# Three banks and three buffers for the early norms at the end of a keep-choice attention layer

### What does this kernel compute?

```python
def _layernorm(x, axis=-1, eps=1e-05):
    m = jnp.mean(x, axis=axis, keepdims=True)
    v = jnp.var(x, axis=axis, keepdims=True)
    return (x - m) / jnp.sqrt(v + eps)

def _L0_attn_b_ref(x, w_attn, w_proj):        # 16 heads of 8
    ...
    scores = jnp.where(causal[None, None], scores, -jnp.inf)
    attn_weights = jax.nn.softmax(scores, axis=-1)
    mean_importance = attn_weights.mean(axis=2)
    mean_importance = mean_importance.at[:, :, -RECENCY:].set(1.0)
    _, idx = jax.lax.top_k(mean_importance, k_keep)
    ...
    s2 = jnp.einsum('bhqd,bhkd->bhqk', q, K_keep) * inv_sqrt_d
    a2 = jax.nn.softmax(s2, axis=-1)
    out = jnp.einsum('bhqk,bhkd->bhqd', a2, V_keep)
    out = out.transpose(0, 2, 1, 3).reshape(B, T, C)
    return out @ w_proj.T

x = x + _L0_ffn_ref(_layernorm(x, axis=-1), ...)                  # layer 1
x = x + _L0_attn_b_ref(_layernorm(x, axis=-1), ...)               # layer 2
x = x + _L0_ffn_ref(_layernorm(x, axis=-1), ...)                  # layer 3
```

### Which lines change?

The norm of the tail gets three banks of `ring` (0 to 2) where it had one, and a buffer for each of the three batches: two of the key stacks, those of batches 0 and 1, are viewed as float32, one for the kept and the squared values, the other for the diagonals and the small own matrices. The norms' start in the tail is 3 steps apart where it was 8. The square on ScalarE comes one step earlier, in the step of its centring; keep and eps come one step earlier too; var, diag, spread and scale keep their distance from the centring.

```diff
-                 given=None, aside=None):
+                 given=None, aside=None, stored=None):
...
+        elif stored:
+            self.kept, self.squares, self.diags, self.own = stored
+            self.smalls = L.sb(key + "_small", [P, self.sets, 2, TT])
...
-        nx = NextNorm(L, ring[:, 0, :], buffers=(rest[:, 0:1, :], rest[:, 1, :], fold[:, :, :]))
+        old, older = (stacks[1][:, :, :, :].rearrange("p i t n -> p (i t) n").bitcast(F32).rearrange("p (n a) c -> p n (a c)", a=2),
+                      stacks[0][:, :, :, :].rearrange("p i t n -> p (i t) n").bitcast(F32).rearrange("p (n a) c -> p n (a c)", a=2))
+        nx = NextNorm(L, *(ring[:, b, :] for b in range(3)), wide=True,
+                      stored=(older[:, 0:3, :], older[:, 3:6, :], old[:, 0:3, :].rearrange("p n (t c) -> p n t c", t=TT),
+                              old[:, 3:6, 0:P]))
...
-            b, r = divmod(x - SLOTS - 2 - later, 8)
+            b, r = divmod(x - SLOTS - 2 - later, 3)
...
-                    if normed(x, 1) is not None:
-                        nx.square(act, normed(x, 1))
+                    if normed(x, 0) is not None:
+                        nx.square(act, normed(x, 0))
...
-                    if normed(x, 2) is not None:
-                        nx.keep(dve, normed(x, 2))
-                    if normed(x, 4) is not None:
-                        nx.eps(dve, normed(x, 4))
+                    if normed(x, 1) is not None:
+                        nx.keep(dve, normed(x, 1))
+                    if normed(x, 3) is not None:
+                        nx.eps(dve, normed(x, 3))
```

### What did one profiled run look like?

The page is one execution under the profiler, slowest core; times in us unless marked ns, Lnnn a source line. Parts: engine busy times, 40 slices in busy tenths (PEclk is TensorE's granted clock), DMA queues, the critical chain, the costliest instruction groups (busy, mean ns, idle before and its releaser), DMA issues. The chain is left out here.

```text
span 2552.1 us, 30191 instructions
## 1 busy us (share of the span) xinstructions
PE 2184.8 (86%) x9808; PEld 884.1 (35%) x9808; DVE 1695.6 (66%) x2460; ACT 1232.1 (48%) x2471; POOL 705.5 (28%) x666
## 2 busy tenths in 40 slices
PE   8999998977569989977987789978889988878877
PEld 2232333422112324344333334333334436533333
DVE  5666675578777745554483754589984447569995
ACT  4556563158548753221363454266645422246653
POOL 1111111042211110121101010079870023049881
PEclk9999999979879989997888999999999999999999
DMA  4000000011000002000000000032210000012220
GB/s 166 1 1 1 1 1 1 6 43 41 12 2 1 1 6 94 1 1 1 1 1 1 1 0 1 1 105 96 83 50 1 0 1 2 1 72 93 95 75 17
DMA packets 25050, 68.65 MB, mean 27 GB/s; under 512 B 3584, under 2 KB 9792, under 8 KB 24128
## 3 DMA queue, kind: packets, MB, share of 16 engines
q1 hardware_dynamic: 24272, 66.23, 7.6%
q10 hardware_dynamic: 624, 0.49, 0.1%
HBM read 58.78 MB, written 1.57 MB: 24 GB/s over the span
## 5 line engine op out<-in xcount | busy, mean ns | idle before, releaser
L3918 POOL TENSOR_TENSOR l_drive<-l_du,l_bsb 128x1024 f32<-128x1024 f32 x126 | 296.3, 2372 | 41.3 <-DVE l_du L3819 26.3
L3670 DVE TENSOR_TENSOR_SCAN l_state<-l_decay,l_drive 128x1024 f32<-128x1024 f32 x128 | 289.9, 2278 | 9.9 <-ACT l_decay L3611 9.3
L3500 PE MATMUL l_py<-l_state,w_const 128*128 128x512 f32 x512 | 255.2, 624 | 41.9 <-DVE l_state L3678 30.1
L244 POOL TENSOR_TENSOR l_nx_small<-l_nx_small,w_norm 128x4 f32<-128x4 f32 x50 | 52.4, 1048 | 820.3 <-DVE l_nx_small L237 820.3
L406 ACT ACTIVATE l_probs<-l_psp,l_stats 128x512 f32<-128x512 f32 x256 | 172.9, 682 | 147.3 <-DVE l_stats L416 147.3
L3611 ACT ACTIVATE l_decay<-l_delta,l_a 128x511 f32<-128x511 f32 x256 | 164.9, 680 | 122.6 <-DVE l_state L3670 122.4
L1409 DVE TENSOR_REDUCE l_tops<-l_ring 128x2 f32<-128x1024 f32 x128 | 151.5, 1220 | 45.1 <-PE l_ring L1400 44.7
L414 DVE TENSOR_REDUCE l_stats<-l_psp 128x2 f32<-128x1024 f32 x128 | 156.1, 1220 | 29.3 <-PE l_psp L366 28.9
L867 DVE SCALAR_TENSOR_TENSOR l_product<-l_psu,w_gated,l_first 128x512 f32<-128x512 f32 x104 | 78.0, 750 | 131.0 <-ACT l_first L841 130.6
L1481 ACT ACTIVATE l_shared<-l_ring 128x512 f32<-128x512 f32 x256 | 138.9, 598 | 45.6 <-PE l_ring L1471 45.5
L3500 PEld LDWEIGHTS l_py<-l_state,w_const 128*128 128x128 f32 x512 | 99.4, 198 | 154.3 <-issue 87.2
(11 more groups left out here) (654 smaller groups left out, 4255.3 us busy)
## 6 DMA issues: line engine op xcount, KB each, us to landing
l_bsb<-l_rows SPq DMA_DIRECT2D x64, 512.0 KB, 3.6
l_csb<-l_rows SPq DMA_DIRECT2D x32, 256.0 KB, 3.2
w_gated<-in_gated SPq DMA_DIRECT2D x1, 3297.5 KB, 10.7
w_mha<-in_mha SPq DMA_DIRECT2D x1, 2568.5 KB, 11.7
w_ssm<-in_ssm SPq DMA_DIRECT2D x2, 1171.0 KB, 14.7
l_stack<-l_v SPq DMA_DIRECT2D x48, 48.0 KB
w_moe<-in_moe SPq DMA_DIRECT2D x1, 2248.0 KB, 18.7
l_stack<-keep_parts SPq DMA_DIRECT2D x24, 48.0 KB
```

The lines of the kernel that those rows point to most:

```text
L3500: mm = pe.matmul(py[:, t, :], eye, state[:, k % STATES, t, :], start=False, stop=k % NS == NS - 1, skip_group_check=True)
L3670: dve.tensor_tensor_scan(state[:, k % STATES, :, :].rearrange("p t s -> p (t s)"), decay[:, k % 2, :, :].rearrange("p t s -> p (t s)"), dr ...
L3918: pool.tensor_tensor(drive[:, k % RING, :, :], du[:, :, :], bsb[:, k // 2 % RING, k % 2, :].unsqueeze(1).to_broadcast([P, CT, S]), ALU.mult)\
```

### How fast was the old version?

| | before |
|---|---|
| time, median of 3 runs | 2553.66 us (2551.21 to 2557.35) |
| the profiled execution's own time | 2553.89 us |
| its span | 2552.1 us |
| PE busy | 2184.8 us (86%) |
| DVE busy | 1695.6 us (66%) |
| ACT busy | 1232.1 us (48%) |
| POOL busy | 705.5 us (28%) |
| first norm's centring, in the tail of layer 2 | from 920.61 us |
| third norm's scale ends | 953.77 us |
| residual of the last batch ends | 955.40 us |
| first matmul of layer 3 | from 956.13 us |

### What was predicted before the run?

One closing chain, from softmax columns to residual and next layer, was taken to set the time, with early norms delaying it. 11 us won, less 3.1 and 1.2, is about 7 less: 2546.5 us, range 2541.5 to 2551.0.

### What happened to the run time?

The kernel needs nearly the same time, 0.27% less.

The changed kernel takes 2547.67 us (median of 20 runs, 2542.99 to 2554.49) against 2553.3 us (20 runs, 2549.73 to 2559.51): a ratio of 0.9973 over all runs (0.9978 between the two medians) with a 95% interval of 0.9965 to 0.9981, faster by 5 to 9 us. The forecast was 2546.5 us, between 2541.5 and 2551.0.

The account below looks back on a forecast made before the run.

Parts of the forecast that it names:

- What the closing part waited for: End of the keep-choice layer: division waits behind the second norm, projection behind the whole third; removing these waits takes away 11 us.
- The size of the closing part: Copy of the last weighted sums through residual: 4.8 us of operations, about 5.6 with hand-overs of 0.1 us each.
- a wait of 1.2 for the third norm's spread: Last transposes wait about 1.2 us more, as the third spread comes soon after its mean, behind GpSimd's power and the diagonal.
- What was given back: Pipeline steps taking two moved norms: two mean matmuls, one centring and one spread between scores lengthen them by 3.1 us.
- The sum: Net over closing chain and pipeline: 11 - 3.1 - 1.2, about 7 us less.
- The rival: In-order engines stop at each moved norm in the pipeline, 8.9 us each, 17.8 against 11 won; about 2560 us; slower 0.04.

### Why was the prediction right?

**The cause.** At the end of the attention layer stands a closing part: a copy of the last weighted sums, transposes, a division, transposes, a copy, the projection and the residual sum of the last batch. The layer norms that the next layer needs are written into the same streams. Such a norm is centred by a matmul, squared, averaged by a second matmul (its mean), raised to a power on GpSimd, made into a diagonal on VectorE, spread by a third matmul (its spread) and scaled on VectorE. The kernel became faster by 5.6 us (2553.3 to 2547.67 us, ratio 0.9973, interval 0.9965 to 0.9981) because the work of the second and third of these norms left its place ahead of the last division and projection. From the copy of the last weighted sums to the residual sum of the last batch it was 15.98 us, and is 5.40 us; without any of the three norms it took 5.09 us.

**What the closing part waited for.** The prediction said that the division stood behind the second norm and the projection behind the whole third norm, and the trace of the kernel before agrees:

```profile
940.08 1.01 POOL L244 TENSOR_TENSOR l_nx_small<-l_nx_small,w_norm 128x4 f32<-128x4 f32 x1 [10.33 <-DVE l_nx_small L237]
941.12 0.69 DVE L251 TENSOR_TENSOR l_fold<-w_norm,l_nx_small 128x512 f32<-128x512 f32 x1 [1.12 <-POOL l_nx_small L244]
...
944.16 2.04 PE L195 MATMUL l_ring<-x,w_norm 128*128 128x512 f32 x2 [0.94 <-DVE xn L278]
945.99 1.06 PE L1547 MATMUL l_aux<-w_const,l_outs 128*128 128x128 f32 x4
947.09 0.60 ACT L1554 ACTIVATE l_outs_t<-l_aux 128x512 f32<-128x512 f32 x1 [0.26 <-PE l_aux L1547]
```

There were three waits, and the first was not TensorE's. The division waited 1.7 us in VectorE's order: its transposes had ended at 940.04 us, but VectorE first had to make the second norm's diagonal (941.12), which waited for GpSimd's power. The transposes of the divided sums then waited 3.7 us (942.30 to 945.99) behind the second norm's spread and the third norm's centring; the centring itself waited for the second norm's output, since both used one bank. The projection's input was ready at 947.69 us, and it started at 952.76, right behind the third norm's spread (950.89), which waited for the norm's own square, mean, power and diagonal. The Trainium skill, "PSUM — Partial Sum Buffer", section "Engine vs sequencer instructions", states that matmuls start and complete in program order; the trace agrees, with these 5.1 us. With three banks and buffers but the norms still eight steps apart, the projection again started 4.3 us after its input was ready, and copy to residual took 11.59 us.

**The bank or the spacing.** The banks and buffers alone bring less than half of the gain in the stretch between the last two residuals: with them, and with the square, keep and eps one step earlier, but the old spacing of eight steps, it took 38.10 us, against 41.21 before and 34.68 in the changed kernel. That kernel took 2550.95 us (ratio 0.999, interval 0.9978 to 1.0002), not clear of the kernel before. The spacing alone was not run. By the program it could not work with one bank, since the second norm's centring waits there for the first norm's output; before the change that output ended 13.35 us after the first norm's centring began (920.61 to 933.96). A buffer for each norm's squares and diagonals adds almost nothing: with one shared buffer the stretch took 34.94 us, against 34.68. Three banks, a kept buffer for each and the spacing are enough for the gain; the banks without the kept buffers were not run.

**The size of the closing part.** For the way from the copy to the end of the residual the forecast had 4.8 us of operations, 0.8 of hand-overs and a wait of 1.2 for the third norm's spread, 6.8 in all; it took 6.09 (941.85 to 947.94), with 4.8 us of operations. The third spread delayed the transposes of the last weighted sums by about 0.7 us, since it runs during the copy: they started 1.39 us after the copy did, and 0.65 before the change.

**What was given back.** In the pipeline ahead of the copy each score waits for the exponentials of the step before, so matmuls of a norm that come between two scores lengthen the step. The forecast was 3.1 us, the length of the matmuls that moved there; the way from the third batch's residual to the copy grew by 4.05 us. Four places carry nearly all of it. In the changed kernel (timeline, TensorE, scores by keys with what stands between them):

```profile
924.05 0.87 PE L1478 MATMUL l_ring<-l_q,l_stack 64*128 64x512 bf16 x2 [0.75 <-ACT l_shared L1488]
924.86 1.36 PE L1501 MATMUL l_acc<-l_shared,l_v 128*32 128x512 f32 x8
926.14 2.08 PE L198 MATMUL l_ring<-x,w_norm 128*128 128x512 f32 x2
928.15 0.66 PE L227 MATMUL l_ring<-keep_stack,w_norm 128*32 128x128 f32 x8
928.74 0.45 PE L1478 MATMUL l_ring<-l_q,l_stack 64*128 64x512 bf16 x2
...
932.00 0.39 PE L1478 MATMUL l_ring<-l_q,l_stack 64*128 64x512 bf16 x2
...
932.82 1.02 PE L198 MATMUL l_ring<-x,w_norm 128*128 128x512 f32 x2
933.77 0.43 PE L227 MATMUL l_ring<-keep_stack,w_norm 128*32 128x128 f32 x8
...
934.13 1.12 PE L273 MATMUL l_ring<-l_stack,w_norm 128*128 128x512 f32 x2
...
935.19 0.39 PE L1478 MATMUL l_ring<-l_q,l_stack 64*128 64x512 bf16 x2
```

The first of these steps in the kernel before:

```profile
924.81 0.87 PE L1471 MATMUL l_ring<-l_q,l_stack 64*128 64x512 bf16 x2 [0.75 <-ACT l_shared L1481]
...
927.91 0.61 PE L1471 MATMUL l_ring<-l_q,l_stack 64*128 64x512 bf16 x2
```

The step at 924.05 lasts 4.69 us, against 3.10 for the same step before (924.81 to 927.91): the second norm's centring moved into it and took 2.08 us, at the lower clock. The step at 932.00 lasts 3.19 us, against 1.77 (931.33 to 933.10), as the third norm's centring and the second norm's mean were added to the spread that had stood there. Another 1.52 us, the third norm's mean and the second norm's spread, came between the last score and the end of the last weighted sums, and 0.49 us was won back where the second centring stood before. The sum set the second centring's move at nothing, as if its old and its new place cost the same. The new one cost 1.59 us (the granted clock was 0.81 from 923 to 927 us and 0.76 from 927 to 931), the old one had cost only 0.49; this 1.1 us is the miss. Without the norms at all the way to the copy is 22.54 us, so that they lengthen it by 6.74 us, where the old placing lengthened it by 2.69.

**What the sum left out.** It priced the projection at the full clock (1.12 us, where it had taken 1.92) and said nothing of why the clock would be there. Before, TensorE was busy for 1.39 us of the four from 940 to 944, and the granted clock then was 0.50 until after 956 us; after the change it stayed at 1.00. With extra matmuls in the waits of the kernel before, and nothing else changed, the clock stayed at 1.00 there too: copy to residual fell to 12.79 us, the next layer's first part, up to its first residual, from 65.38 to 63.80 us, and the kernel took 2551.22 us (ratio 0.9985, interval 0.9974 to 0.9996). So of the 10.58 us won behind the copy, about 3.2 are the clock's and 7.4 the waits'; the next layer's first part gave 1.66 us more. The Trainium skill, "TensorE: Matmul & The Clock Gate", section "What's actually happening", says that the array's clock is halved or full by how busy the engine has been; the trace agrees: the third norm's spread took 2.07 us before, and 1.13 us after. That the forecast had the right clock was luck: in the trace without the three norms it fell soon after the copy, and the projection took 1.73 us.

**The rival.** The way to a slower kernel was that each of the moved norms would stop the pipeline for 8.9 us, 17.8 us in all, as much as the third had cost the projection. That price was too high from the start: the 8.9 us, from the division's reciprocal to the third norm's spread, hold the closing part's own multiply, transposes and copy and the end of the second norm, and the projection's own wait was 5.1 us. The pipeline grew by 4.05 us; the moved matmuls of the norms show no idle time before them there, since three steps lie between the norms and each found its input ready.

**Trace and median.** Between the two profiled executions layer 3's first residual came 9.12 us earlier (0.93 of that before the stretch), and the end 10.3; the medians differ by 5.6 us. The profiled execution of the changed kernel, 2543.61 us, is one of its fastest. The gain in the stretch does not hang on that: with the one shared buffer the profiled execution took 2553.93 us, and the stretch 34.94 us. The 1.66 us of the next layer do: there that part took 65.42 us. So the forecast's closeness to the median, 2546.5 against 2547.67 us, is in part luck: the closing part came out 0.7 us shorter than forecast and the pipeline 1 us longer, two misses that nearly cancel, and the clock's share of the gain was in no term.

### What carries over to other kernels?

At the end of a layer, look in TensorE's stream, and in VectorE's, for work that isn't needed by the layer's last product but is written ahead of it: whatever it waits for, the product waits for, and the share of busy time does not show it. Moving such work into a pipeline is paid for too: what TensorE does between two dependent scores lengthens the step, here by 4.05 us for 10.58 won. Price both at the clock that the stretch had, and ask which clock the new order leaves.

### What did the runs show of the hardware?

The clock was not the same in executions that did the same closing work in the same order. With one shared buffer for the norms' squares and diagonals, the way from the copy to the residual took 5.41 us, and in the changed kernel 5.40; but in the one execution the granted clock fell to 0.69 in the four microseconds from 948, in the other it stayed at 1.00, and the next layer's first part took 65.42 and 63.72 us. Over the changed kernel's 20 runs, the fastest (2542.99 us) had a mean granted clock of 0.950 and the slowest (2554.49 us) one of 0.940; the correlation of time and mean clock over the 20 is -0.88.
